# Projecting queries, keys and values in the stage that ranks the edges

**Profiler page.** One profiled execution on the slowest core, in us unless ns is written; L12 is line 12 of the kernel. 1 busy time (PEld: TensorE's weight loads), 2 busy tenths in 40 slices (PEclk: granted clock), 3 DMA queues, 4 the chain that ended last, 5 costly groups with the idle time before them and its releaser, 6 DMA issues. The chain is left out here.

```text
span 4243.1 us, 62685 instructions
## 1 busy us (share of the span) xinstructions
PE 3499.0 (82%) x16587; PEld 2629.1 (62%) x16588; DVE 2527.2 (60%) x5146; ACT 1596.5 (38%) x4996; POOL 544.8 (13%) x542
## 2 busy tenths in 40 slices
PE   0279986777999999997666199989998996899999
PEld 0146653334555555554534178978887895798988
DVE  9877768888999999997975422422342312332321
ACT  0066644555877888776133211111110000321211
POOL 0000000004444444442310000000000000000000
PEclk9999998998999999998988599999999998999999
DMA  3031111237777777774100654675576543301010
GB/s 136 7 112 35 35 35 61 128 144 251 247 248 248 246 247 247 249 248 148 41 16 8 211 175 149 197 258 154 165 255 190 161 143 106 94 23 39 26 35 17
DMA packets 252920, 587.04 MB, mean 138 GB/s; under 512 B 24763, under 2 KB 120334, under 8 KB 251243
## 3 DMA queue, kind: packets, MB, share of 16 engines
q1 hardware_dynamic: 185963, 339.53, 24.7%
q0 software_dynamic: 66816, 245.68, 18.1%
HBM read 471.28 MB, written 113.69 MB: 138 GB/s over the span
## 5 line engine op out<-in xcount | busy, mean ns | idle before, releaser
L1985 PE MATMUL psA<-adj,x_hi 125*128 125x500 f32 (+1 forms) x2100 | 775.4, 369 | 135.0 <-DVE x_lo L2115 87.6
L1985 PE MATMUL psA<-adj,x_lo 125*128 125x500 f32 (+1 forms) x2100 | 772.3, 368 | 0.0
L987 POOL DMA_INDIRECT t_kv<-kv_d,t_index x464 | 469.5, 1012 | 851.3 <-PE t_psA L1100 434.3
L1100 PE MATMUL t_psA<-t_kv,t_oh 128*125 128x261 f32 x1856 | 462.4, 391 | 64.4 <-DVE acc L1179 50.6
L1985 PEld LDWEIGHTS psA<-adj,x_hi 125*128 125x128 f32 x2100 | 398.7, 190 | 186.4 <-DMA adj<-adj_d 137.1
L1100 PEld LDWEIGHTS t_psA<-t_kv,t_oh 128*125 128x125 f32 x1856 | 332.2, 187 | 241.0 <-issue 94.5
L1028 ACT ACTIVATE t_kv<-t_kv 128x64 f32<-128x64 f32 x1856 | 466.8, 334 | 6.2 <-issue 6.2
L1083 PE MATMUL t_psQ<-q,t_ohT 125*128 x928 | 446.4, 604 | 0.4 <-issue 0.3
L1985 PEld LDWEIGHTS psA<-adj,x_lo 125*128 125x128 f32 x2100 | 398.8, 190 | 46.3
L2079 DVE TENSOR_TENSOR z_lo<-psA,z_hi 128x500 fp32r<-128x500 f32 (+1 forms) x84 | 46.5, 616 | 602.7 <-ACT z_hi L2033 602.7
L2033 ACT CAST z_hi<-psA 128x500 fp32r<-128x500 f32 (+1 forms) x84 | 38.6, 547 | 795.4 <-PE psA L1985 795.4
(11 more groups left out here) (433 smaller groups left out, 6767.7 us busy)
## 6 DMA issues: line engine op xcount, KB each, us to landing
adj<-adj_d SPq DMA_DIRECT2D x300, 250.0 KB, 2.7
adj<-adj_d SPq DMA_DIRECT2D x225, 188.0 KB, 2.4
adj_d<-slab SPq DMA_DIRECT2D x4, 6250.0 KB, 17.2
adj_d<-slab SPq DMA_DIRECT2D x3, 4700.0 KB, 15.8
member<-key_d SPq DMA_DIRECT2D x8, 1664.0 KB, 19.8
hi_d<-st_hi SPq DMA_DIRECT2D x50, 256.0 KB
lo_d<-st_lo SPq DMA_DIRECT2D x50, 256.0 KB
x_hi<-hi_d SPq DMA_DIRECT2D x10, 1280.0 KB, 8.9
```

The lines of the kernel that those rows point to most:

```text
L987: nc.gpsimd.indirect_dma_start(kv[:, 2 * (u % U) + h, :], None, kv_d, bass.IndirectOffsetOnAxis(ap=index[:, u // MAC % 2, col:col + 1], ax ...
L1100: t = nc.tensor.matmul(psA[0:T, a, 0:AH], oh[:, u % U, h, :], kv[:, 2 * (u % U) + h, D + a * AH:D + (a + 1) * AH], start=(h == 0), stop=(h ...
L1985: t = nc.tensor.matmul(psA[:, f, 0:w], xs[k][0:T, s, f * P:(f + 1) * P], ring[0:T, n % AR, 0:w], start=(s == 0 and k == 0), stop=(s == NT ...
```

**Timings so far.**

| what | us |
|---|---|
| median of three runs (4246.5 to 4251.87) | 4246.93 |
| profiled execution, its own time | 4244.9 |
| its span | 4243.1 |
| stage of `place_edges` | 0 to 206.2 |
| stage of `project` | 206.2 to 631.6 |
| all that follows | 631.6 to the end |

**Computes.**

```python
y = layernorm(x)                       # x: 3125 x 512
K, Q, V = y @ Wk + bk, y @ Wq + bq, y @ Wv + bv     # each 512 x 512
att = softmax over the edges into a node of (Q[receiver] . K[sender]) / 8, per head
x = x + (sum over those edges of att * V[sender]) @ Wff + bff
```

**Change tried.**

`place_edges` and `project` become `place_and_project` and `deal_edges`. Keys are read in 32 pieces of 13 columns into a ring of four buffers, and they are read a second time for the bucket starts, since they no longer stay. Twenty of the 25 tiles are normalized and projected between the pieces of the first reading, five around the second. The bias goes into PSUM by a two-row matmul (high and low part), and ScalarE empties PSUM. Dealing keeps its instructions and has a stage to itself. Scratch tiles lie in `q`, which is allocated earlier.

```diff
-NP = 8
+NP = 32
 KP = EC // NP
+MR, SR = 4, 3
+S1, TAIL = 20, 8
+X_GROUPS = ((0, 5), (5, 13), (13, 19), (19, NT))
...
-        member = sb("member", [P, CB * CR * P], BF16)
-        seen = sb("seen", [P, 2, KP * P], BF16)
+        member = sb("member", [P, MR, W], BF16)
+        seen = sb("seen", [P, SR, W], BF16)
...
+        def steps_at(p):
+            return range(-(-p * S1 // NP), -(-(p + 1) * S1 // NP))
+        def ranks_at(t):
+            return [p for p in range(NP) if min(p * 3 * S1 // NP + 2, 3 * S1 - 1) == t]
...
         def _(sp):
+            def load_member(n):
+                if NP <= n < NP + MR:
+                    sp.wait_ge(seen_ready, n - MR + 1)
+                elif n >= NP + MR:
+                    sp.wait_ge(based, n - NP - MR + 1)
+                elif n >= MR:
+                    sp.wait_ge(seen_ready, n - MR + 1)
+                s = slice(n % NP * W, (n % NP + 1) * W)
+                sp.dma_start(member[:, n % MR, :], key_d[s].rearrange("(o n) -> o n", o=1).to_broadcast([P, W])
+                             ).then_inc(key_in[n % MR], 16)
...
+            load_x(0)
+            for n, v in enumerate((bq, bk, bv)):
+                sp.dma_start(b_raw[:, n * D:(n + 1) * D], v.rearrange("(o n) -> o n", o=1).to_broadcast([2, D])
+                             ).then_inc(b_in, 16)
+            for n, M in enumerate((Wq, Wk, Wv)):
+                sp.dma_start(w[:, n], M.rearrange("(k p) n -> p k n", p=P)).then_inc(w_in[n], 16)
             sp.wait_ge(key_ready, 1)
             sp.dma_start(key_d.rearrange("(b r m) -> r b m", b=CB, r=CR),
...
+            sp.wait_ge(bias_ready, 1)
             sp.wait_ge(key_out, 16)
-            for n in range(NP):
-                s = slice(n * KP * P, (n + 1) * KP * P)
-                sp.dma_start(member[:, s], key_d[s]...).then_inc(key_in[n], 16)
+            for n in range(MR):
+                load_member(n)
+            sp.wait_ge(values_turned, 1)
+            load_x(1)
             load_nibble_weights(nc, sp, nibble_w, nibble_in, Wa, ba, Ws, bs)
+            sp.wait_ge(wlo_ready, 3)
+            load_x(2)
+            load_x(3)
+            sp.wait_ge(filled, 2)
+            for p in range(NP):
+                load_member(p + MR)
+                for n in steps_at(p):
+                    if n >= 2:
+                        store_kv(n - 2)
+            for n in range(NP + MR, 2 * NP):
+                load_member(n)
...
         def _(pe):
+            def product(i, n):
...
+                nc.tensor.matmul(psM[0:T, n, :], ones2[:, 0:T], b_st[:, n, :], start=True, stop=False)
...
+            for n in range(S1):
+                transposes(n)
+                for j in range(3):
+                    if n:
+                        product(n - 1, j)
+                    for p in ranks_at(3 * n + j):
+                        ranks(p)
...
+            for n in range(NP):
+                bases(n)
+                if n % TAIL == TAIL - 1:
+                    i = S1 + n // TAIL
+                    if i < NT:
+                        transposes(i + 1) if i + 1 < NT else None
+                        for j in range(3):
+                            product(i, j)
...
         def _(dve):
+            def step(n):
+                if 0 < n <= NT:
+                    low(n - 1)
+                if n < NT:
+                    normalize(n)
+                if n + 1 < NT:
+                    statistics(n + 1)
...
             for n in range(NP):
+                for i in steps_at(n):
+                    step(i)
...
+                link(belong(n))
...
+            for n in range(NP):
+                belong(NP + n).then_inc(member_ready, 1)
+                if n % TAIL == TAIL - 1:
+                    i = S1 + 1 + n // TAIL
+                    if i <= NT:
+                        step(i)
...
+def deal_edges(nc, sb_in, pos, edge_src, edge_dst, slot_src, slot_dst):
...
         def _(pe):
+            for k in range(EC):
+                r = k % HR
+                pe.wait_ge(hot_ready, k + 1)
+                pe.wait_ge(scaled, k + 1)
+                for a in range(2):
+                    t = nc.tensor.matmul(psS[:, a, 0:SC], hot[:, r, SC + a * P:SC + (a + 1) * P], hot[:, r, 0:SC],
+                                         start=(k == 0), stop=(k == EC - 1))
+                t.then_inc(dealt, 1)
```

More of the change, by code:

```diff
@@ L40 @@
 NB = NT * Q
-NP = 8
+NP = 32
 KP = EC // NP
+MR, SR = 4, 3
+S1, TAIL = 20, 8
+EARLY, LATE = 5, 13
+X_GROUPS = ((0, EARLY), (EARLY, LATE), (LATE, 19), (19, NT))
 MID = N // 2
@@ L233, in place_edges, with early @@
         base = sb("base", [P, EC, 2], BF16)
-        pw = ph.enter_context(nc.psum_tensor("pw", [P, 2, 2, 512], F32))
+        w_hi = sb("w_qkv_hi", [P, 3, KT, D], F32R)
+        w_lo = sb("w_qkv_lo", [P, 3, KT, D], F32R)
+        b_st = sb("b_qkv_st", [2, 3, D], F32R)
+        ones2 = sb("ones2", [2, P], F32R)
+        stats = sb("stats", [P, 2, 6])
+        mv = sb("mv", [P, 2, 2])
+        std = sb("std", [P, 2, 1])
+        rstd = sb("rstd", [P, 2, 1])
+        y = sb("y", [P, 2, D])
+        yT_hi = sb("yT_hi1", [P, 2, KT * T], F32R)
+        yT_lo = sb("yT_lo1", [P, 2, KT * T], F32R)
+        kv = sb("kv", [P, 2, KW])
+        def early(first_tile, rows_, cols):
+            return xq[0:rows_, first_tile * D:first_tile * D + cols]
+        edges = early(EARLY, CR, 2 * D).bitcast(I32).rearrange("r (a m) -> r a m", a=2)
+        src_f, dst_f, tile_of, fifth, local = (early(EARLY + 2 + n, CR, D) for n in range(5))
+        key = early(EARLY + 7, CR, D // 2).bitcast(BF16)
+        w = xq[:, LATE * D:(LATE + 12) * D].rearrange("p (n k d) -> p n k d", n=3, k=KT)
+        spare = member[:].rearrange("p r w -> p (r w)").bitcast(F32)
+        b_raw, b_low = (spare[0:2, n * 3 * D:(n + 1) * 3 * D] for n in range(2))
+        pB = ph.enter_context(nc.psum_tensor("pB", [P, 2, 512], F32))
         pR = ph.enter_context(nc.psum_tensor("pR", [P, 512], F32))
-        pT = ph.enter_context(nc.psum_tensor("pT", [P, 2, 512], F32))
         pC = ph.enter_context(nc.psum_tensor("pC", [P, 512], F32))
+        psT = ph.enter_context(nc.psum_tensor("psT1", [P, 512], F32))
+        psM = ph.enter_context(nc.psum_tensor("psM1", [P, 3, 512], F32))
         nibble_in, w2_turned = sem("nibble_in"), sem("w2_turned")
@@ L241, in place_edges @@
         chain, key_ready, key_out = sem("deal_chain"), sem("key_ready"), sem("key_out")
-        key_in = [sem(f"key_in{n}") for n in range(NP)]
-        seen_ready, ranked, total_ready, summed, size_ready, started, base_ready, based, ends_ready, stepped = (
-            sem("e_" + n) for n in ("seen_ready", "ranked", "total_ready", "summed", "size_ready", "started",
+        key_in = [sem(f"key_in{n}") for n in range(MR)]
+        seen_ready, ranked, member_ready, total_ready, summed, size_ready, started, base_ready, based, ends_ready, stepped = (
+            sem("e_" + n) for n in ("seen_ready", "ranked", "member_ready", "total_ready", "summed", "size_ready", "started",
@@ L245, in place_edges @@
                                     "base_ready", "based", "ends_ready", "stepped"))
-        id0, values_ready, values_turned, w2_taken = sem("id0"), sem("values_ready"), sem("values_turned"), sem("w2_taken")
+        id0, values_ready, values_turned, values_taken, w2_taken = (
+            sem(n) for n in ("id0", "values_ready", "values_turned", "values_taken", "w2_taken"))
+        w_in = [sem(f"wqkv_in{n}") for n in range(3)]
+        x_in = [sem(f"p1_x_in{j}") for j in range(len(X_GROUPS))]
@@ new lines, in place_and_project @@
+        b_in, chain1 = sem("bqkv_in"), sem("p1_chain")
+        (whi_ready, wlo_ready, bhi_ready, bias_ready, var_ready, std_ready, y_ready, yT_psum, hi_ready, lo_ready, m_ready,
+         evicted, filled) = (
+            sem("p1_" + n) for n in ("whi_ready", "wlo_ready", "bhi_ready", "bias_ready", "var_ready", "std_ready", "y_ready",
+                                     "yT_psum", "hi_ready", "lo_ready", "m_ready", "evicted", "filled"))
+        kv_out = [sem("p1_kv_out0"), sem("p1_kv_out1")]
@@ L279, in _, with ranks, bases, transposes @@
                                     pattern=[[1, P]], channel_multiplier=-1).then_inc(pool_consts, 1)
+            nc.gpsimd.memset(kv[:, :, D:D + 1], 1.0).then_inc(filled, 1)
+            nc.gpsimd.memset(kv[:, :, D + 1:AW], 0.0).then_inc(filled, 1)
         @block.tensor
         def _(pe):
+            def ranks(n):
+                pe.wait_ge(seen_ready, n + 1)
+                for k in range(KP):
+                    t = nc.tensor.matmul(pR[:, n * KP + k:n * KP + k + 1], seen[:, n % SR, k * P:(k + 1) * P],
+                                         one16[:, 0:1], start=True, stop=True)
+                t.then_inc(ranked, 1)
+            def bases(n):
+                pe.wait_ge(member_ready, n + 1)
+                for k in range(n * KP, (n + 1) * KP):
+                    t = nc.tensor.matmul(pB[:, k // 256, 2 * (k % 256):2 * (k % 256) + 2],
```

(268 more changed lines are left out.)

153 lines of the change are left out of this document (30 added, 123 removed).

**Outcome.** Run time went up by 0.51%.

| | before | after |
|---|---|---|
| median, us (five runs each) | 4246.5 (4244.82 to 4251.87) | 4265.86 (4263.56 to 4273.33) |
| ratio after to before | | 1.0051, 95% interval 1.0039 to 1.0063 |
| profiled execution: its own time, its span | 4244.9, 4243.1 | 4266.52, 4264.8 |
| first stage (ranking; after: ranking and projecting) | 0 to 206.2 | 0 to 433.5 |
| second stage (before: projecting and dealing; after: dealing) | 206.2 to 631.6 | 433.5 to 652.3 |

The kernel became slower by half a per cent. Of the 21.7 us by which the two profiled spans differ, 20.7 us lie ahead of `adjacency`: the second stage became 206.6 us shorter, the first 227.3 us longer.

A forecast was written before the change was run, and what follows sets the result against it. VectorE was to bound the ranking loop, ending near 260 us; TensorE and loads in series add about 95 us, ScalarE-bound dealing 228 us. Sum 583 us against 631 us, 48 us saved: 4198 us, range 4165 to 4240 us.

The forecast's parts named there:

- the 48 us: Over the first 631 us: ranking, projecting and dealing were to sum to 583 us, saving 48 us; faster had chance 0.86.
- The pace of the ranking loop: Ranking loop: VectorE at 10.7 us per tile, TensorE needing about 10 us, so some 214 us for 20 tiles.
- projecting hides under the scan: Ranking loop: projecting, about 10 us of TensorE per tile, was to fit beside VectorE's 10.7 us.
- 6.5 us for the dealing beside a tile: Second stage before the change: dealing took about 6.5 us of a tile's 15.0 us on TensorE, projecting some 8.5 us.
- Dealing alone: Dealing stage after the change: ScalarE sets it, 728 products 0.29 us apart, 213 us, with start and end 228 us.
- The start: Before and early in the ranking loop: keys queue behind weights and x; loop's start 36 us, stall 10 us.
- the second reading of the keys, with the last five tiles between, is serial between TensorE and the loads: about 95 us: Behind the ranking loop: TensorE and key loads take turns, about 95 us, so the first stage ends near 355 us.
- The clock, the forecast's way to slower: Ranking loop: TensorE's brief waits halve its clock, +180 us over 20 tiles, net about 4375 us; slower had chance 0.08.

**Why the prediction was wrong.**

The main cause, stated outright: the change made the engines wait for edge keys. VectorE stood still for 21.7 us at the start of the ranking loop, where it ranks one piece of keys after another, and TensorE for 41.5 us behind the loop, where the keys are read a second time; before, the wait for keys was 5.5 us in all. These waits took the 48 us that the forecast of 4198 us had counted on and most of the 21 us on top. With both cut, by eight buffers for pieces of keys in place of four and by issuing the pieces ahead of the remaining x and the small weights, the same change takes 4200.0 us, 1.1% less than before; as made, it takes 4265.86 us, 0.5% more.

- **The pace of the ranking loop was right.** The forecast said that projecting hides under the scan and that VectorE still sets the pace, some 214 us for 20 tiles. The loop took 238.0 us, of which 21.7 us was one wait; that leaves 216.3 us. With the wait removed by the order of loads alone it was 216.5 us, with VectorE busy for 209.9 us of it. TensorE was busy for 210.6 us there, so projecting fits under the scan with nothing to spare. One figure on the way, 6.5 us for the dealing beside a tile, lies under the 7.0 us that 181.4 us over 26 tiles make; nothing later hangs on it.
- **Dealing alone was right, and a little better.** The forecast was 228 us, set by ScalarE with 728 products 0.29 us apart (211 us; it wrote 213); dealing took 218.8 us, with ScalarE busy for 212.7.
- **The start was mis-sized.** The forecast gave the loop's start 36 us and a stall of 10 us. The first piece came under the compare at 43.3 us and the stall was 21.7 us. The buffer of the fifth piece was free at 48.8 us, but SyncE came to its load only at 67.75 us, behind the small weights and 3 MB of x, and the piece landed 25.3 us later (the median of all pieces is 4.7 us), while VectorE had been ready for it since 71.4 us. Moving those loads behind later pieces took the kernel to 4243.17 us. No run told the two apart: SyncE was at the small weights from 35.15 to 60.2 us, and x was on its way when the load was issued.
- **The step that failed was "the second reading of the keys, with the last five tiles between, is serial between TensorE and the loads: about 95 us".** It was serial, but from the end of the loop to the start of dealing it took 152.2 us. The forecast named the wait and did not work it through. In a turn TensorE uses eight pieces and then projects a tile, and while it projects (from 315.60 to 329.36 us in the first turn) it frees no key buffer. Four buffers serve half of a turn; the loads for the other half are issued when the products are over, and TensorE idles for about 11 us of each turn (gaps of 3.79, 5.53, 0.52, 0.52 and 0.73 us in the first). With eight buffers alone, its waits for key pieces went from 41.5 to 1.7 us, the stretch took 105.1 us and the kernel 4216.31 us.
- **The clock, the forecast's way to slower, came in a small form.** It was to halve in the ranking loop; there the granted clock was 0.96 over the whole and 1.00 with the stall gone. It fell in the turns behind the loop, to 0.69 and 0.70, where TensorE does short two-column matmuls and waits. A tile's first products then took 0.63 us each by the records and the later ones 0.39 us, the lower and the higher of the two levels, 1.2 and 2.4 GHz. Transposes and products of a tile took 13.76 us there, and 10.67 us in the first turn of the run with eight buffers, where the clock stayed at 1.00; that is 3 us a turn, some 12 of the 152 us by estimate. Removing the waits gave back less: in the run with both edits TensorE waited for key pieces 0.5 us in all, yet the clock over the stretch was 0.84, and a tile behind the two-column matmuls still began with products of 0.63 us.

The account closes: the loop ended 21 us later than forecast (281.3 against 260), the stretch was 57 us longer (152.2 against 95), dealing 9 us shorter. 48 less 21 less 57 plus 9 is 21 us lost, as measured. That the kernel with both edits comes within 2 us of the forecast is in part luck: its loop starts 8 us later than forecast and its stretch is 11 us longer (106.1 us), while the loop with its stall is 8 us and dealing 9 us shorter.

What stays open: the last 10 us of the first stage in the changed kernel, from the issue of the last store of keys and values at 423.4 us to the start of dealing at 433.5 us, have nothing beside them. Before, dealing ran in the same stage. No run isolated this.

**What to carry to other kernels.**

Where one engine both uses up a ring's buffers and does other work between, let the ring hold all that it uses in one turn: count the buffers against the turn, not only against the latency of one load. Here four buffers for a turn of eight pieces cost 47 us and eight did not; no size between was tried. A load that feeds an engine's next step should not be queued behind loads that are needed much later, and after moving it one looks for the next user of the same queue, here the store of a tile. And a second reading of data that used to stay on the chip was priced here by when its buffers came free, not by its bytes.

**What the runs showed of the hardware that was not expected.**

Loads and stores over 125 partitions moved far more slowly than loads over 128. The DMA view of the changed kernel from 70 to 93 us, in 40 slices (busy share of the 16 engines in tenths, then GB/s), first with x alone, and from about 80 us, when the issue of the fifth key piece was over, with keys too:

```profile
DMA  3333333333333333337999999999998433333333
GB/s 128 128 125 135 125 125 125 125 128 128 125 125 125 128 125 125 128 128 252 340 209 195 224 203 239 239 236 203 224 233 174 92 110 132 125 125 125 140 122 122
```

x, 125 partitions, runs at 125 to 128 GB/s in most slices, with three tenths of the engines busy. The kernel before shows the same step on one queue, from 224 to 262 us: the end of the weights and biases, 128 partitions with rows of 2 KB, and then x, 125 partitions with rows of 2 KB.

```profile
DMA  9994333333333333343333333333333333333333
GB/s 388 375 323 153 127 127 123 127 127 123 116 127 125 125 129 127 125 142 127 125 119 123 127 125 127 125 129 125 123 125 119 116 129 121 127 129 114 134 129 127
```

The key pieces of the kernel before, over 128 partitions, reached 426 GB/s at a share of nine tenths in its first 60 us. The last store of the changed kernel, 125 rows, moved its 0.52 MB at 138 GB/s and less, at a share of 0.2 to 0.3. The Trainium skill, "DMA: Bandwidth & Descriptors", section "Why a DMA increments its semaphore by 16 and not by 1", says that a transfer is spread over the largest number of engines up to 16 that divides the slowest dimension of both its sides. By that rule 125 rows go to 5 of 16 engines, and the share of 0.3 here agrees with 5/16; no run here changed the number of rows. It bears on the stall of 21.7 us at the start of the ranking loop: 3 MB of x at 128 GB/s takes 24 us, an estimate from the rows above, and the keys stood behind it.
